# Setup cut to what the first batch needs, the second attention's head norms spread over three quarters, and a shorter inverse root

**Profile.** The page is one execution under the profiler, slowest core; times in us unless marked ns, Lnnn a source line. Parts: engine busy times, 40 slices in busy tenths (PEclk is TensorE's granted clock), DMA queues, the critical chain, the costliest instruction groups (busy, mean ns, idle before and its releaser), DMA issues. The chain is left out here.

```text
span 2467.2 us, 46993 instructions
## 1 busy us (share of the span) xinstructions
PE 2057.7 (83%) x14679; PEld 1001.8 (41%) x14679; DVE 1906.5 (77%) x5670; ACT 1462.2 (59%) x3341; POOL 1216.6 (49%) x1708
## 2 busy tenths in 40 slices
PE   1799999999988787588888889886588899999992
PEld 0222222222222454344444444443356667666661
DVE  7599999999996686577778787784787777767655
ACT  0288888888888222267676767674245556555551
POOL 0533434343321000566676767663445777766776
PEclk9999999999999999589899999998699999999996
DMA  3432423323230850323324242331123344433453
GB/s 86 102 80 53 100 58 79 79 63 95 53 79 2 328 217 1 91 65 79 79 58 100 54 105 54 87 71 47 61 89 100 109 119 124 120 107 114 127 142 100
DMA packets 223650, 226.92 MB, mean 92 GB/s; under 512 B 33072, under 2 KB 186544, under 8 KB 223408
## 3 DMA queue, kind: packets, MB, share of 16 engines
q1 hardware_dynamic: 151760, 165.14, 25.1%
q0 software_dynamic: 16384, 33.59, 4.5%
q10 hardware_dynamic: 55264, 25.19, 3.6%
HBM read 96.48 MB, written 125.76 MB: 90 GB/s over the span
## 5 line engine op out<-in xcount | busy, mean ns | idle before, releaser
L618 ACT ACTIVATE l_PT<-l_ps 128x512 f32<-128x512 f32 (+2 forms) x1792 | 915.5, 568 | 316.5 <-PE l_ps L502 308.4
L698 DVE TENSOR_REDUCE l_nmax<-l_ps 128x1 f32<-128x512 f32 (+2 forms) x1280 | 778.3, 658 | 93.3 <-PE l_ps L483 64.3
L483 PE MATMUL l_ps<-KT,QT 48*128 48x512 bf16 (+3 forms) x2048 | 614.1, 355 | 104.3 <-DVE l_nmax L698 48.7
L502 PE MATMUL l_ps<-QT,KT 64*128 64x512 bf16 (+3 forms) x2048 | 568.5, 349 | 3.0 <-ACT l_PT L618 2.6
L518 PE MATMUL l_ps<-l_PT,vv 128*32 128x512 f32 (+3 forms) x4096 | 473.8, 536 | 16.1 <-POOL l_PT L814 12.0
L483 PEld LDWEIGHTS l_ps<-KT,QT 48*128 48x128 bf16 x2048 | 160.6, 95 | 631.6 <-DVE l_nmax L698 401.5
L695 DVE CUSTOM_DVE_ANT_0 l_thrown<-l_ps,mask 128x512 bf16<-128x512 f32 (+1 forms) x512 | 305.4, 620 | 113.4 <-PE l_ps L483 110.3
L1158 PE MATMUL moe_ps<-moe_w,moe_xinT 128*128 x638 | 340.1, 616 | 0.0
L1269 POOL DMA_INDIRECT rows_in<-moe_xn,moe_scat_idx x256 | 246.9, 964 | 163.9 <-DVE moe_scat_idx L1453 88.0
L1282 POOL DMA_INDIRECT moe_yg<-rows_out,moe_gat_idx x256 | 246.9, 964 | 80.3 <-issue 77.4
L1213 ACT ACTIVATE moe_xinT<-moe_ps,norm_w 128x128 f32<-128x128 f32 x319 | 116.6, 365 | 271.7 <-PE moe_ps L1170 184.3
(11 more groups left out here) (241 smaller groups left out, 3146.9 us busy)
## 6 DMA issues: line engine op xcount, KB each, us to landing
l_spread<-l_slots SPq DMA_DIRECT2D x128, 384.0 KB, 5.3
rows_in<-ffn_blank SPq DMA_DIRECT2D x4, 8192.0 KB, 48.4
QT<-l_spread SPq DMA_DIRECT2D x128, 192.0 KB, 4.5
KT<-l_spread SPq DMA_DIRECT2D x128, 192.0 KB, 5.2
moe_xin<-rows_in SPq DMA_DIRECT2D x319, 64.0 KB
rows_out<-moe_y ACTq DMA_DIRECT2D x319, 64.0 KB
x<-in_L_attn_x_dram SPq DMA_DIRECT2D x8, 512.0 KB, 7.2
QT<-l_mrows SPq DMA_DIRECT2D x256, 6.0 KB
```

Source lines behind the costliest of these rows:

```text
L483: mm = pe.matmul(ps[:, bank, n_keys * a:n_keys * (a + 1)], QT[rows, par, pair, i * P:(i + 1) * P], KT[rows, par, pair, 0:n_keys], start=Tr ...
L502: mm = pe.matmul(ps[:, bank, m * a:m * (a + 1)], KT[rows, own, pair, i * P:(i + 1) * P], QT[rows, own, pair, SEQ - m:SEQ], start=True, sto ...
L618: act.activation(weights_of(r, i, heads), ps[:, ring(S2, n - 2, k), 0:widths[i] * len(heads)], ACT.Exp, scale=scale).then_inc(exp_done, 1)
L698: dve.tensor_reduce(to, of, X_AXIS, ALU.max, negate=True).then_inc(s1_used, 1)
```

**Starting point.**

| | before |
|---|---|
| time, median of 3 runs | 2468.23 us (2465.85 to 2469.01) |
| profiled execution, its own time / its span | 2468.94 / 2467.2 us |
| TensorE matmuls, busy | 2057.7 us (83%) |
| VectorE busy | 1906.5 us (77%) |
| ScalarE busy | 1462.2 us (59%) |
| GpSimd busy | 1216.6 us (49%) |
| mean granted TensorE clock | 0.939 of full |
| VectorE fills of QT and KT rows in setup (L257, L258) | 6.9 + 13.8 us, 4 instructions |
| VectorE statistics of x in setup (L292) | 12.5 us, 64 instructions |
| x loads in setup | 8 of 512 KB, 7.2 us from issue to landing |

**Computes.**

```python
x = x + attention0(layernorm(x), Wq, Wk, Wv)            # 16 heads of 8, scale 128 ** -0.5, no mask
x = x + swiglu_int(layernorm(x), w_gate, w_up, w_down)  # hidden 384, int32 weights / 127
x = x + attention1(layernorm(x), ...)                   # 16 heads of 8, causal
x = x + experts(layernorm(x), ...)                      # 8 experts, top 2, 2 loops

def attention1(x, ...):
    q, k, v = heads(x @ Wq.T), heads(x @ Wk.T), heads(x @ Wv.T)
    q = layernorm(q, gq, bq)        # over the 8 columns of a head, eps 1e-5
    k = layernorm(k, gk, bk)
    scores = where(causal, q @ k.T, -1e30)
    return join(softmax(scores) @ v) @ Wo.T + bo
```

**Modification.** Setup. The loads are put in another order (first chunk of x, then the weights, then two more chunks; integer weights from ScalarE's queue). The two fills of KT rows go to GpSimd as float32 words whose halves are both 1.0 in bf16, and the two of QT rows go into the first block of layer 0's attention, with the last five loads of x, the small loads, the statistics of tiles 8 to 63 and the centering of layer 1's Wq and Wk (class `Opening`). Statistics of tiles 0 to 7 stay in setup. Transposes land in five PSUM banks instead of two, and ScalarE copies the first three weights and the integer ones out. 

Inverse root. The first two Newton steps become one step of third order: seed, two products, two combined operations, one Newton step, 8 operations for 10. It is used in all stages.

Second attention. The head norm's sums and root on VectorE stood at u = 0, 2, 3, 5, 7, 9 of quarter 2; now they stand at u = 9 of quarter 1, u = 1, 4, 8 of quarter 2, and u = 0, 3 of quarter 3. On GpSimd the product with the root comes behind the update of x in quarter 3 instead of ahead of it.

```diff
--- before.py
+++ after.py
+ONE_TWICE = 1.0019378662109375
...
-RSQRT_LINKS = 9
+SEED_LINKS, CUBIC_LINKS, NEWTON_LINKS = 1, 4, 2
+RSQRT_LINKS = SEED_LINKS + CUBIC_LINKS + NEWTON_LINKS
+CUBIC = 0.375
 def rsqrt_seed(c, y, v):
     c.link(c.eng.tensor_scalar(y.bitcast(I32), v.bitcast(I32), -0.5, RSQRT_SEED, ALU.mult, ALU.add))
+def cubic_root(c, y, v, t):
+    c.link(c.eng.tensor_tensor(t, y, y, ALU.mult))
+    c.link(c.eng.tensor_tensor(t, v, t, ALU.mult))
+def cubic_step(c, y, t):
+    c.link(c.eng.scalar_tensor_tensor(t, t, -10.0 / 3.0, t, ALU.add, ALU.mult))
+    c.link(c.eng.scalar_tensor_tensor(y, t, 5.0, y, ALU.add, ALU.mult))
 def newton(c, y, v, t):
     e = c.eng
     c.link(e.tensor_tensor(t, y, y, ALU.mult))
-    c.link(e.scalar_tensor_tensor(t, v, -0.5, t, ALU.mult, ALU.mult))
-    return e.scalar_tensor_tensor(y, t, 1.5, y, ALU.add, ALU.mult)
+    c.link(e.scalar_tensor_tensor(t, v, -0.5 * CUBIC ** 3, t, ALU.mult, ALU.mult))
+    return e.scalar_tensor_tensor(y, t, 1.5 * CUBIC, y, ALU.add, ALU.mult)
 def rsqrt(c, y, v, t):
     rsqrt_seed(c, y, v)
-    for k in range(2):
-        c.link(newton(c, y, v, t))
+    cubic_root(c, y, v, t)
+    cubic_step(c, y, t)
     return newton(c, y, v, t)
...
-def centers(dve, chain, center, stats):
-    c = Chain(dve, chain, 0)
+def centers(dve, chain, center, tiles, start=0):
+    c = Chain(dve, chain, start)
+    stats = center["stats"][:, tiles, :]
     even, odd = stats[:, :, 1], stats[:, :, 4]
-    nmean, rstd, var, diff = (center[k][:, :] for k in ("nmean", "rstd", "var", "diff"))
+    nmean, rstd, var, diff = (center[k][:, tiles] for k in ("nmean", "rstd", "var", "diff"))
...
+CHUNK, CHUNKS, EARLY_CHUNKS = 8, 8, 3
+def load_chunk(sp, x, x_dram, x_in, k):
+    own = slice(CHUNK * k, CHUNK * k + CHUNK)
+    sp.dma_start(x[:, own, :], x_dram[:, own, :]).then_inc(x_in[k], 16)
+def setup(nc, x, w, sides, ints, tri, kept, center, packed, heads, x_in, x_dram):
+    L0 = 3
+    n_mats = len(sides)
...
+            load_chunk(sp, x, x_dram, x_in, 0)
+            for k, (_, src) in enumerate(sides):
+                sp.dma_start(raw[:, k, :], src).then_inc(first_in if k < L0 else second_in, 16)
+            for k in range(1, EARLY_CHUNKS):
+                load_chunk(sp, x, x_dram, x_in, k)
...
+            pool.wait_ge(const, 2)
+            for n, k in enumerate((32, 96)):
+                pool.memset(kept["KT"][k:k + 32, :, :, :].rearrange("p a q t -> p (a q t)").bitcast(F32), ONE_TWICE).then_inc(const, 1)
+                pool.wait_ge(const, 3 + n)
+            for m in (w["mask"], w["identx"], w["corner"], w["cornerx"]):
+                last = pool.memset(m[:, :], 0.0)
+            pool.memset(kept["nought"][:, :, :], 0.0)
+            pool.memset(tri[:, :, :], 1.0).then_inc(const, 1)
+            pool.wait_ge(const, 5)
...
-            pe.wait_ge(w_in, 16 * n_mats)
+            pe.wait_ge(first_in, 16 * L0)
             for k in range(n_mats):
...
+                if k == L0:
+                    pe.wait_ge(second_in, 16 * (n_mats - L0))
+                bank, at = (0, k) if k < L0 else (1, k - L0)
+                mm = pe.transpose(ps[:, bank, at * P:at * P + P], raw[:, k, :], w["ident"][:, :])
+                if k in (L0 - 1, n_mats - 1):
+                    mm.then_inc(turned, 1)
+            pe.wait_ge(scaled, 1)
+            for m in range(len(ints)):
+                for c in range(3):
+                    mm = pe.transpose(ps[:, 2 + m, c * P:c * P + P], rawf[:, 3 * m + c, :], w["ident"][:, :])
+                mm.then_inc(turned, 1)
...
+        @block.scalar
+        def _(act):
+            for k, (_, srcs) in enumerate(ints):
+                for c in range(3):
+                    act.dma_start(rawi[:, 3 * k + c, :], srcs[c]).then_inc(ints_in, 16)
+            act.wait_ge(turned, 1)
+            for k in range(L0):
+                placed(lambda to, of: act.activation(to, of, ACT.Copy), k)
+            for m, (dst, _) in enumerate(ints):
+                act.wait_ge(turned, 3 + m)
+                act.activation(dst, ps[:, 2 + m, 0:3 * P].rearrange("p (c d) -> p c d", c=3), ACT.Copy)
         @block.vector
         def _(dve):
             dve.memset(kept["vv"][:, :, :, :, :], 0.0).then_inc(kept_zero, 1)
+            dve.memset(kept["mcols"][:, :], 0.0)
             dve.wait_ge(kept_zero, 1)
-            dve.memset(kept["mcols"][:, :], 0.0)
-            for k in (32, 96):
-                dve.memset(kept["QT"][k:k + 32, :, :, :].rearrange("p a q t -> p (a q t)"), 0.0)
-                dve.memset(kept["KT"][k:k + 32, :, :, :].rearrange("p a q t -> p (a q t)"), 1.0)
             ones = kept["vv"][:, :, :, :, :].rearrange("p a t (s o j) c -> p (a t s) o j c", s=2, o=2)
             for o in range(2):
                 dve.memset(ones[:, :, o, :, 16 * o + HD], 1.0)
-            dve.wait_ge(w_in, 16 * n_mats)
+            dve.wait_ge(x_in[0], 16)
+            for t in range(CHUNK):
+                last = dve.bn_stats(center["stats"][:, t, :], x[:, t, :])
+            last.then_inc(stats_made, 1)
+            dve.wait_ge(stats_made, 1)
+            centers(dve, center_chain, center, slice(0, CHUNK))
+            dve.wait_ge(ints_in, 16 * 3 * len(ints))
             dve.tensor_scalar(rawf[:, :, :], rawi[:, :, :], 1.0 / 127.0, None, ALU.mult).then_inc(scaled, 1)
...
+            dve.wait_ge(turned, 2)
+            for k in range(L0, n_mats):
+                placed(dve.tensor_copy, k)
+class Opening:
...
+    def loads(self, sp):
+        for k in range(EARLY_CHUNKS, CHUNKS):
+            load_chunk(sp, self.x, self.x_dram, self.x_in, k)
+        for dst, src in self.small:
+            sp.dma_start(dst, src).then_inc(self.small_in, 16)
+    def fills(self, dve):
+        for k in (32, 96):
+            last = dve.memset(self.kept["QT"][k:k + 32, :, :, :].rearrange("p a q t -> p (a q t)"), 0.0)
+        last.then_inc(self.rows_set, 1)
+        for t in range(CHUNK, BATCHES * TILES):
+            if t % CHUNK == 0:
+                dve.wait_ge(self.x_in[t // CHUNK], 16)
+            last = dve.bn_stats(self.center["stats"][:, t, :], self.x[:, t, :])
+        last.then_inc(self.stats_made, 1)
+        dve.wait_ge(self.stats_made, 1)
+        centers(dve, self.center_chain, self.center, slice(CHUNK, BATCHES * TILES))
+        c = Chain(dve, self.deep_chain, 0)
+        for k, m in enumerate(self.deep):
+            last = dve.tensor_reduce(self.wsum[:, k, :, :], m.rearrange("p (g e c) -> p g c e", e=HD, c=8), X_AXIS, ALU.add)
+            if k == 0:
+                last.then_inc(self.centered, 1)
+        c.link(last)
+        c.link(dve.tensor_scalar(self.wsum[:, :, :, :], self.wsum[:, :, :, :], -1.0 / HD, None, ALU.mult))
+        for k, m in enumerate(self.deep):
+            each = m.rearrange("p (g e c) -> p g c e", e=HD, c=8)
+            dve.tensor_tensor(each, each, self.wsum[:, k, :, :].unsqueeze(3).to_broadcast([P, 2, 8, HD]), ALU.add)
...
+                                if late and b == -1 and a == 0:
+                                    sp.wait_ge(late.rows_set, 1)
                                 sp.wait_ge(written[a], 32 * (b + 2))
...
+            if late:
+                late.loads(sp)
             run(sp, step)
+            if late:
+                sp.wait_ge(late.small_in, 16 * len(w["small"]))
...
-                    if causal and qd == 2 and within(b + 2, BATCHES):
+                    if causal and qd in (1, 2, 3) and within(b + 2, BATCHES):
                         head = Chain(dve, head_chain, HEAD_LINKS * (b + 2))
-                        if u == 0:
+                        var_, root, scratch = gvar[:, :], grs[:, :], gtmp[:, :]
+                        if qd == 1 and u == 9:
                             dve.wait_ge(squared, 2 * (b + 2) + 1)
                             variance(0)
-                        if u == 2:
+                        if qd == 2 and u == 1:
                             dve.wait_ge(squared, 2 * (b + 2) + 2)
                             head.link(variance(1))
-                        if u == 3:
+                        if qd == 2 and u == 4:
                             head.n = 1
-                            head.link(dve.tensor_scalar(gvar[:, :], gvar[:, :], 1.0 / HD, 1e-5, ALU.mult, ALU.add))
-                            rsqrt_seed(head, grs[:, :], gvar[:, :])
-                        if u in (5, 7):
-                            head.n = 3 * ((u - 3) // 2)
-                            head.link(newton(head, grs[:, :], gvar[:, :], gtmp[:, :]))
-                        if u == 9:
-                            head.n = 9
-                            newton(head, grs[:, :], gvar[:, :], gtmp[:, :]).then_inc(rstd_ready, 1)
+                            head.link(dve.tensor_scalar(var_, var_, 1.0 / HD, 1e-5, ALU.mult, ALU.add))
+                            rsqrt_seed(head, root, var_)
+                        if qd == 2 and u == 8:
+                            head.n = 2 + SEED_LINKS
```

(126 more changed lines are left out.)

**Forecast.** VectorE alone was taken to set the pace in the opening and the second attention's quarter 2: -37 - 31 - 4 = -72, so 2396 us. The range allowed quarter 2 gaining only 1 us a batch or a falling clock; slower case near 2475 us.

**Effect.** Change in run time: -4.6%.

The changed kernel takes 2354.99 us in the median of eight runs (2354.38 to 2359.98), against 2468.27 us before: ratio 0.9539, 95% interval 0.9523 to 0.9555, or 113 us less. The profiled execution is one of the slower ones, 2360.53 us with a span of 2358.8 us, so the traces differ by 108.4 us and not by 113.

The account below looks back on a forecast made before the run.

Parts of the forecast that it names:

- a smaller gain in quarter 2: Second attention, reason for the range: quarter 2 gains only 1 us a batch.
- a fallen clock: Reason for the range: the granted clock, 0.93 to 1.00 before the change, falls when TensorE idles less; no size given.
- its neighbours ... grow by a few tenths. I take 2.2 us a batch: Second attention: quarter 2 falls to about 10 us, neighbours near TensorE's limit grow slightly; over 14 batches, -31 us.
- The opening: Setup before the barrier: VectorE and GpSimd each need 16 to 19 us, removing about 39 us; net -37 us.
- SyncE's extra loads: Start of layer 0's attention: these loads may delay the first spreading by 1 or 2 us.
- fits barely: Layer 0's attention: the moved work takes some 26 us on VectorE, which idled 29.71 us behind the barrier.
- Shorter roots elsewhere: Gated unit and experts: shorter roots shorten chains by two small operations, -4 us together.
- The way to a slower kernel: Second attention: GpSimd's product waits for quarter 3's root, delaying maxima and masks; every batch grows 3 us, total near 2475 us.

**Why the prediction was wrong.**

The kernel became 113 us faster, where 72 us (2396 us) had been forecast; both reasons that it gave for its range, a smaller gain in quarter 2 and a fallen clock, lead above that time and not below it. The direction and the two main places were right; the main cause of the result, the second attention's 59 us in the traces (63 us between the medians of kernels that differ in its head norms only), had been put at 31 us. It comes from VectorE's work leaving the quarter that it filled, 2.7 us a batch, and from the TensorE clock that this quarter's waits had lowered, 1.3 us a batch.

- **Second attention, the step that failed: "its neighbours ... grow by a few tenths. I take 2.2 us a batch".** The term was 3.1 us off quarter 2 less 0.9 us for its neighbours, with nothing for the clock. A batch lost 4.0 us (42.7 to 38.64). Quarter 2 was foreseen to fall from 13.08 to about 10 us and came to 9.62. The 0.9 us then charged to the neighbours was not there: quarter 1 took 1.1 us of work more on VectorE and kept its 9.39 us, quarter 0 kept 10.53, and quarter 3, which took 1.5 us of work more, became shorter, 9.10 us instead of 9.9 in the mean. The neighbours were said to be near TensorE's limit. In quarter 1, at full clock in both kernels, TensorE is busy 8.70 of 9.39 us, and the added work still fitted beside VectorE's own: its busy time rose from 6.74 to 7.61 of the 9.39 us. In quarter 3 the busy time was itself stretched by the lower clock: 9.84 us at 0.84, against 8.26 us at 1.00.
- **The clock was seen from the wrong side.** The prediction named it only as a risk, should TensorE idle less. Its own rows had the sign, a granted clock of 0.93 in the quarter where TensorE waits most. It was the reverse: in the kernel before TensorE was busy only 1.56 of 3.30 us near the end of quarter 2, and the granted clock over the 3.40 us that followed was 0.62. With the second attention's head norms as before and 33 small matmuls of zeros put into those waits, the clock stayed at 1.00 and the kernel took 2397.9 us instead of 2417.97. That is 20 of the 63 us, 1.3 us of the 4.0 in a batch (42.7 to 41.39), shown without taking any work from VectorE. The Trainium skill, page "TensorE: Matmul & The Clock Gate", section "HAM oscillation — how this bites in real kernels", describes waits for a DMA that make every piece of work start at the lower clock; here the longest wait was 1.35 us, for VectorE and not for a DMA, and some of the matmuls behind it met the lower clock too.
- **The rest of a batch is VectorE's work, and that was sized about right.** At full clock quarter 2 is as long as VectorE's busy time plus 0.3 to 0.4 us: 12.64 with 12.26 busy (three Newton steps, all in quarter 2), 11.64 with 11.33 (short root, all in quarter 2), 9.62 with 9.33 (spread). Against that stands 0.28 us more in quarter 3 (8.82 to 9.10). So VectorE's part is 3.02 - 0.28 = 2.7 us a batch, against 2.2 forecast, and the clock's 1.3 us was left out altogether. Of the 2.7 us, 1.0 came with the shorter root and 1.7 with the spreading, taken in that order; with the work spread and three Newton steps kept, a batch takes 38.76 us, only 0.12 more.
- **The opening: 42.5 us, forecast 37 us.** The setup was put at 16 to 19 us and ends at 15.6, 3.4 us less than the 19 that the sum used. The sum also charged 2 us for SyncE's extra loads. They did hold the first spreading of layer 0's attention back by 2.5 us, but TensorE's first scores were no later for it. VectorE's moved work, put at 26 us and measured at 26.1, "fits barely", as was said, with 2.20 us to spare, and the first maxima came as much earlier as the barrier. The mechanism held, two terms were taken too high.
- **Shorter roots elsewhere: 6.9 us, forecast 4 us.** The gated unit became 6.1 us shorter, and TensorE's waits there for VectorE's normalized tile fell from 21.3 to 15.5 us; with three Newton steps put back they are 21.3 us again. The experts changed by 0.8 us.
- **The way to a slower kernel was too dark.** It had GpSimd's product wait for the late root and hold back the rest, at 3 us a batch. The wait is there, but small: 1.19 us in a quarter 3 of the changed kernel. With the product put back ahead of the update of x it is 2.43 us, and the kernel takes 2364.63 us, 0.52 us a batch more; as changed, the update fills part of the wait.

Not settled: why in the kernel with only the spreading undone the clock fell in some batches and not in others, with equal work in each. And the first batches and the last ones differ by 1 to 3 us from kernel to kernel with no difference in their program. At the end of the attention the granted clock differs with them (the same quarter takes 8.41 us at 1.00 with three Newton steps spread, and 9.61 at 0.82 in the changed kernel); why was not followed.

**What to carry to other kernels.**

A stretch whose length is one engine's busy time plus a few tenths is bound by that engine's work. Work moved out of it counts nearly in full until something else becomes the limit, and costs little in neighbours where that engine idles, even where TensorE looks full: here 2.5 us of VectorE's work moved, quarter 2 became 2.0 us shorter, and a neighbour 0.3 us longer. Before calling a stretch TensorE's limit, look at the granted clock there: if TensorE idles just ahead of it, the stall costs twice, once as a wait and once as slower matmuls behind it. A few matmuls of zeros into a bank that is being summed are a cheap way to price that second part, and to avoid it where the work can't be moved.

**What was not expected of the hardware.**

- More work on TensorE made the kernel faster: 33 extra matmuls of 64x128 in each of 13 batches, 20 us less.
- In one execution, quarters of equal work took 8.82 us at a granted clock of 1.00 and 11.75 us at 0.77.
- Two fills of 32 rows by 4096 float32 words took 7.07 us on GpSimd, two of 4096 words on VectorE 3.47 us each: the two engines fill at nearly the same pace.
